# Five shared PSUM banks for products and side jobs, three for decays, and exponentials two units ahead

## What was changed

The decay banks go from two to three and the exponentials stand two units ahead in place of one. The six banks of products and side jobs become five, in one pool. A new step of the plan walks through all takes of a bank in order, estimates when each will have been read, and gives each take the bank that is free earliest; TensorE waits for the reader of the bank's last owner. The order of the work and the ticks stay.

```diff
-BANKS = 2
-EXP_LEAD = 1
-MAINS = 3
-SIDES = 3
+BANKS = 3
+EXP_LEAD = 2
+POOL = 5
...
+    def place_banks(self):
+
+        read = {"win": 0.2, "down": 0.25, "out": 0.25, "mean": 0.3, "msum": 0.1, "vsum": 0.1, "in": 0.9, "var": 0.9}
+        takes = []
+        for tick, jobs in enumerate(self.jobs_at):
+            n = self.product_at[tick]
+            product = []
+            if n is not None:
+                s, j = divmod(pair_of(n), 4)
+                if not is_up(n):
+                    free = self.tick_of[4 * (n // 4) + 1] + 1.35
+                else:
+                    free = tick + (2.35 if j else 1.55)
+                product = [(("product", n), free)]
+            side = []
+            for key in jobs:
+                side.append((key, tick + 1 + read.get(key[0], 0.6)))
+                if key[0] == "var" and key[1] in self.alone:
+                    side.append((("awake", key[1]), tick))
+            early = n is not None and n % FFN == 0
+            order = side + product if early else product + side
+            takes += [(tick + k / len(order), key, free) for k, (key, free) in enumerate(order)]
+        free_at, owner, turns = [0.0] * POOL, [None] * POOL, [0] * POOL
+        self.bank_of, self.owner_before, self.turn_of = {}, {}, {}
+        for now, key, free in takes:
+            k = min(range(POOL), key=lambda k: (free_at[k], k))
+            self.bank_of[key], self.owner_before[key] = k, owner[k]
+            if key[0] != "awake":
+                owner[k] = key
+            if key[0] not in ("awake", "product"):
+                turns[k] += 1
+                self.turn_of[key] = turns[k]
+            free_at[k] = free
...
-        main = [pb(f"main{k}") for k in range(MAINS)]
-        side = [pb(f"side{k}") for k in range(SIDES)]
+        banks = [pb(f"side{k}") for k in range(POOL)]
         decay = [pb(f"decay{k}") for k in range(BANKS)]
...
+            def wait_free(key):
+
+                owner = plan.owner_before[key]
+                if owner is None:
+                    return
+                if owner[0] != "product":
+                    wait_read(pe, owner)
+                    return
+                n = owner[1]
+                s, j = divmod(pair_of(n), 4)
+                if not is_up(n):
+                    pe.wait_ge(sem["gate_read"], 4 * s + j + 1)
+                elif j == 0:
+                    pe.wait_ge(sem["up_read"], 4 * s + 1)
+                else:
+                    pe.wait_ge(sem["compared"], 3 * s + j)
...
             def side_bank(key):
 
-                k = index[key]
-                if k >= SIDES:
-                    pe.wait_ge(sem[f"side_read_{k % SIDES}"], k // SIDES)
-                return side[k % SIDES]
+                wait_free(key)
+                return bank_of(key)
```

More of the change, by code:

```diff
@@ L174, in __init__ @@
         self.place_weights()
+        self.place_banks()
     def place_projections(self):
@@ L359, in build @@
             "skip_loaded_0", "skip_loaded_1", "bc_stored",
-            *(f"side_read_{k}" for k in range(SIDES)),
+            *(f"side_read_{k}" for k in range(POOL)),
             *(f"rows_loaded_{k}" for k in range(ROWS)),
@@ L380, in wait_read @@
         def wait_read(eng, key):
-            k = index[key]
-            eng.wait_ge(sem[f"side_read_{k % SIDES}"], k // SIDES + 1)
+            eng.wait_ge(sem[f"side_read_{plan.bank_of[key]}"], plan.turn_of[key])
         def conv_of(b, e):
@@ L420, in bank_of, with main @@
         def bank_of(key):
-            return side[index[key] % SIDES]
+            return banks[plan.bank_of[key]]
+        def main(n):
+            return banks[plan.bank_of["product", n]]
         def read_of(key):
-            return sem[f"side_read_{index[key] % SIDES}"]
+            return sem[f"side_read_{plan.bank_of[key]}"]
         def u_stores(b, e):
@@ L619, in _ @@
         def _(pe):
+            def wait_free(key):
[13 more added lines that the diff above has]
+                    pe.wait_ge(sem["compared"], 3 * s + j)
             def product(n):
                 i = n // FFN
[L623 to L630, removed]
+                wait_free(("product", n))
                 if i == 0:
@@ L638, in product @@
                         pe.wait_ge(sem["normed_ready"], KD * i + k + 1)
-                    nc.tensor.matmul(main[n % MAINS][:], hi[:, k, :], zhi[:, k, :], start=(k == 0), stop=False)
-                    nc.tensor.matmul(main[n % MAINS][:], hi[:, k, :], zlo[:, k, :], start=False, stop=False)
-                    mm = nc.tensor.matmul(main[n % MAINS][:], lo[:, k, :], zhi[:, k, :], start=False, stop=(k == KD - 1))
+                    nc.tensor.matmul(main(n)[:], hi[:, k, :], zhi[:, k, :], start=(k == 0), stop=False)
+                    nc.tensor.matmul(main(n)[:], hi[:, k, :], zlo[:, k, :], start=False, stop=False)
+                    mm = nc.tensor.matmul(main(n)[:], lo[:, k, :], zhi[:, k, :], start=False, stop=(k == KD - 1))
                 mm.then_inc(sem["product_ready"], 1)
             def side_bank(key):
-                k = index[key]
-                if k >= SIDES:
-                    pe.wait_ge(sem[f"side_read_{k % SIDES}"], k // SIDES)
-                return side[k % SIDES]
+                wait_free(key)
+                return bank_of(key)
             def quarters(key, x):
@@ L802, in keep_awake @@
             def keep_awake(i):
[L804 to L807, removed]
+                wait_free(("awake", i))
                 for _ in range(AWAKE):
-                    nc.tensor.matmul(main[n % MAINS][:], pick[:], sq[:, KD - 1, :], start=True, stop=True)
+                    nc.tensor.matmul(banks[plan.bank_of["awake", i]][:], pick[:], sq[:, KD - 1, :], start=True, stop=True)
             def run_side(key):
@@ L899, in silu @@
                     wait_job(act, ("down", s - 2, KD - 1))
-                nc.scalar.activation(h[s % 2][:, j, :], main[gate_of(pair) % MAINS][:], ACT.Silu).then_inc(sem["gate_read"], 1)
+                nc.scalar.activation(h[s % 2][:, j, :], main(gate_of(pair))[:], ACT.Silu).then_inc(sem["gate_read"], 1)
             def magnitude(pair):
@@ L910, in magnitude @@
                 if j:
-                    nc.scalar.activation(main[(gate_of(pair) + 2) % MAINS][:], h[s % 2][:, j, :], ACT.Abs).then_inc(sem["magnitude_ready"], 1)
+                    nc.scalar.activation(main(gate_of(pair) + 2)[:], h[s % 2][:, j, :], ACT.Abs).then_inc(sem["magnitude_ready"], 1)
                 if j < 3:
@@ L1200, in multiply @@
                 dve.wait_ge(sem["gate_read"], pair + 1)
-                nc.vector.tensor_tensor(h[s % 2][:, j, :], main[(gate_of(pair) + 2) % MAINS][:], h[s % 2][:, j, :],
+                nc.vector.tensor_tensor(h[s % 2][:, j, :], main(gate_of(pair) + 2)[:], h[s % 2][:, j, :],
                                         ALU.mult).then_inc(sem["up_read"], 1)
@@ L1212, in compare @@
                     dve.wait_ge(sem["selected"], 4 * COUNTED.index(s - 1) + 4)
-                nc.vector.tensor_tensor(cmp[:, first:first + j, :], ab[:, 0:j, :], main[(gate_of(pair) + 2) % MAINS][:].unsqueeze(1).broadcast_to([P, j, L]),
+                nc.vector.tensor_tensor(cmp[:, first:first + j, :], ab[:, 0:j, :], main(gate_of(pair) + 2)[:].unsqueeze(1).broadcast_to([P, j, L]),
                                         ALU.is_ge).then_inc(sem["compared"], 1)
```

## The program it belongs to

```
def ffn(x):            # used twice, 2048 inner features
    h = silu(x @ w_gate) * (x @ w_up)
    keep the two largest |h| of each four
    return h @ w_down

def ssm(x):            # E = 1024, N = 16
    u = silu(conv(xn @ W_in.T)); skip = xn @ W_skip.T
    delta = softplus(u @ Wd1.T @ Wd2.T + bd2)
    h_t = exp(delta_t * A) * h_(t-1) + (delta_t * u_t) * B_t     # per e, n
    y_t = sum_n h_t * C_t
    return ((y + u * W_D) * silu(skip)) @ W_out.T

x = x + 0.5 * ffn(norm(x)); x = x + ssm(norm(x)); x = x + 0.5 * ffn(norm(x))
```

## Baseline

| what | value |
|---|---|
| time, median of 3 runs | 3588.35 us (3585.91 to 3592.87) |
| the profiled execution, its own time | 3583.97 us |
| its span in the trace | 3582.0 us |
| TensorE (PE) busy | 3358.4 us, 94% |
| VectorE (DVE) busy | 3028.8 us, 85% |
| GpSimd (POOL) busy | 2598.5 us, 73% |
| ScalarE (ACT) busy | 2001.7 us, 56% |
| mean granted TensorE clock | 0.98 of full |

### Profiler output for the unedited kernel

One profiled execution on the slowest core, in us unless ns is written; L12 is line 12 of the kernel. 1 busy time (PEld: TensorE's weight loads), 2 busy tenths in 40 slices (PEclk: granted clock), 3 DMA queues, 4 the chain that ended last, 5 costly groups with the idle time before them and its releaser, 6 DMA issues. The chain is left out here.

```text
span 3582.0 us, 38967 instructions
## 1 busy us (share of the span) xinstructions
PE 3358.4 (94%) x11958; PEld 2126.1 (59%) x12020; DVE 3028.8 (85%) x3597; ACT 2001.7 (56%) x2760; POOL 2598.5 (73%) x1625
## 2 busy tenths in 40 slices
PE   8999999999999999999999999998979889988899
PEld 6775667556655665556655665555545555555567
DVE  5546998789999889989898899988998988999934
ACT  5546657557565665566555675555555566454422
POOL 1315876667877779868787789878888878989913
PEclk9999999999999999999999999999999989999999
DMA  9656566657656666466665675646646556545433
GB/s 361 218 188 194 171 211 214 212 177 223 211 182 215 199 222 211 158 211 214 185 210 179 203 229 177 217 147 210 222 125 211 169 179 220 189 146 190 138 124 115
DMA packets 243469, 696.44 MB, mean 194 GB/s; under 512 B 23536, under 2 KB 23792, under 8 KB 233584
## 3 DMA queue, kind: packets, MB, share of 16 engines
q1 hardware_dynamic: 173632, 559.72, 44.8%
q10 hardware_dynamic: 69632, 134.23, 14.2%
HBM read 619.94 MB, written 76.55 MB: 194 GB/s over the span
## 5 line engine op out<-in xcount | busy, mean ns | idle before, releaser
L1399 POOL TENSOR_TENSOR scan_in<-du,scan_rows 128x512 f32<-128x512 f32 x1024 | 1316.1, 1298 | 685.0 <-DVE decay L1273 595.1
L1273 DVE TENSOR_TENSOR_SCAN decay<-decay,scan_in 128x512 f32<-128x512 f32 x1024 | 1251.7, 1222 | 143.0 <-ACT decay L875 134.4
L875 ACT ACTIVATE decay<-delta,small 128x512 f32<-128x512 f32 x1024 | 699.1, 688 | 958.4 <-DVE scan_out L1283 952.1
L1412 POOL TENSOR_TENSOR y<-y,scan_out 128x1024 f32<-128x1024 f32 x512 | 1226.3, 2395 | 0.6 <-DVE scan_out L1283 0.6
L639 PE MATMUL main<-zhi,wunit 128*128 128x512 f32 x2048 | 910.0, 444 | 55.5 <-DVE cmp L1213 33.1
L641 PE MATMUL main<-zhi,wunit 128*128 128x512 f32 x2048 | 818.7, 400 | 0.0
L640 PE MATMUL main<-zlo,wunit 128*128 128x512 f32 x2048 | 817.4, 399 | 0.0
L731 PE MATMUL side<-h,wdown 128*128 128x512 f32 x1760 | 798.4, 597 | 18.0 <-ACT sq L1002 6.8
L1283 DVE TENSOR_TENSOR scan_out<-decay,scan_rows 128x512 f32<-128x512 f32 x1024 | 702.4, 686 | 27.6 <-POOL y L1412 2.1
L731 PEld LDWEIGHTS side<-h,wdown 128*128 128x128 f32 x1760 | 333.4, 191 | 384.5 <-issue 348.4
L862 ACT ACT_TABLE_LOAD x407 | 522.2, 1283 | 7.1
(11 more groups left out here) (109 smaller groups left out, 2862.5 us busy)
## 6 DMA issues: line engine op xcount, KB each, us to landing
wunit<-hl_dram SPq DMA_DIRECT2D x480, 512.0 KB, 4.4
scan_rows<-bc_dram ACTq DMA_DIRECT2D x256, 512.0 KB, 5.6
wdown<-down_w_dram SPq DMA_DIRECT2D x256, 256.0 KB, 3.2
wmam<-mam_dram SPq DMA_DIRECT2D x128, 512.0 KB, 4.0
hl_dram<-wunit SPq DMA_DIRECT2D x32, 512.0 KB, 5.3
skip_dram<-skb SPq DMA_DIRECT2D x64, 256.0 KB, 4.3
delta<-skip_dram SPq DMA_DIRECT2D x16, 1024.0 KB, 7.3
wmam<-wout_dram SPq DMA_DIRECT2D x32, 512.0 KB, 4.3
```

What stands on the lines that cost most here:

```text
L875: nc.scalar.activation(decay[u % BANKS][:], delta[:, e, :], ACT.Exp, scale=aneg[:, e * N + n:e * N + n + 1]).then_inc(sem["decay_ready"], 1)
L1273: nc.vector.tensor_tensor_scan(decay[u % BANKS][:], decay[u % BANKS][:], db[u % INPUTS][:], 0.0, ALU.mult, ALU.add).then_inc(sem["state_re ...
L1399: nc.gpsimd.tensor_tensor(db[u % INPUTS][:], du[:, e, :], rows[m % ROWS][:, 0, :], ALU.mult).then_inc(sem["input_ready"], 1)
L1412: nc.gpsimd.tensor_tensor(y[:, e:e + 2, :], y[:, e:e + 2, :], scan_out[:, k:k + 2, :], ALU.add).then_inc(sem["sum_ready"], 1)
```

## A guess before measuring

TensorE and VectorE were taken to alternate as the limit: TensorE from 900 to 1350 us, waiting on VectorE's late-freed banks from 2250 to 3150 us. 3588 - 45 (35 waits, 10 clock) + 15 = 3558 us, 8 in 10 between 3515 and 3600.

## Timing with the edit

Run time went down by 1.7%.

The changed kernel takes 3527.23 us, median of five runs (3525.57 to 3530.42), against 3588.35 us for the kernel before: a ratio of 0.9831, 95% interval 0.9820 to 0.9842, or about 61 us less. The range of the prediction holds it; the gain is twice the 30 us that were forecast.

What follows compares the result with a forecast made beforehand.

Steps and rivals of the forecast that it cites:

- 80 to 110 us of VectorE's waits for the exponential go: At ScalarE's table switches: a third decay bank and lead of two remove 80 to 110 of VectorE's 134.4 us of waits.
- Only the waits between 1350 and 3150 us lie on the path, 35 us: Between 1350 and 3150 us, where TensorE has some 5% idle, shorter exponential waits save 35 us; before, next to nothing.
- 10 us for a clock that falls less often: On TensorE, whose clock fell to 0.94 and 0.96 from 2250 to 3150 us: 10 us saved by fewer clock falls.
- Five banks in place of six cost 15 us: Products and side jobs lose one of six banks: 15 us of new bank waits, despite some ease for side lines.
- The other side: five banks tie TensorE to VectorE where it is 98% busy, 3610 us: In stretches with TensorE 98% busy, 3% of about 1800 us is lost, ending near 3610 us; slower given 0.22.

## Looking back

### Why the prediction was right in its direction and half in its size

The main cause of the 61 us is that VectorE no longer runs out of exponentials at ScalarE's table switches, and that the bank for it was taken from a pool that is cheaper than fixed turns. With two decay banks and a lead of one put back in the changed kernel, the time was 3575.44 us and the wait for the exponential 132.9 us in place of 16.5 us: 46 us of the gain hang on the third decay bank and the lead. The other 14 us are the pool of five. These 14 us are a difference: with two decay banks as before and all six other banks in one planned pool, the kernel was 40 us faster than before, and taking the sixth bank out of that pool cost 25 us.

So the forecast missed by 31 us almost wholly in one term: 15 us were counted as the price of the sixth bank, where pooling and the lost bank together gained 14 us. The other two terms, 35 us of waits and 10 us of clock, came to the right sum, 45 us forecast and 46 us measured, but by luck: the waits gave less and the clock more than was counted.

- *80 to 110 us of VectorE's waits for the exponential go.* Right in mechanism, slightly under: from 134.4 to 16.5 us, 118 us. The third bank alone, with the exponentials one unit ahead, left 71.6 us, and that kernel took 3542.57 us; the second unit of lead took most of the rest and another 15 us of time.

- *Only the waits between 1350 and 3150 us lie on the path, 35 us.* This step failed in its place and in its size. TensorE's share of 98% between 900 and 1350 us was taken for a floor. The first 320 of the 1024 scan units took 1035.5 us with two decay banks and a lead of one put back, with TensorE busy for 98% of it, and 1024.5 us in the changed kernel: 11 us, 4.7 us of them idle time of TensorE. The next 320 units gave 8.6 us and the last 384 gave 24.3 us. In all 26.1 us of TensorE's idle time went, in place of 35. Most of that are waits of TensorE until VectorE has added a result to the residual stream (the rows with `res_r`), which fell from 44.6 to 25.3 us. VectorE's own wait for the exponential fell by 116 us between these two kernels, and 46 us came out in the time. Of the rest, 36 us stand in four waits of VectorE for TensorE's results that grew, and 13 us in its wait for ScalarE's part of the convolution.

- *10 us for a clock that falls less often.* Mis-sized: TensorE's busy time for the same matmuls fell by 20.9 us between the kernel with two decay banks in the pool of five and the changed kernel, while the mean granted clock rose from 0.980 to 0.987. As an estimate from these means, 71 us of clock were lost in a span of 3570.6 us and 46 us in one of 3523.6 us, 25 us apart, so the clock can account for the 20.9 us. One case in the kernel before shows what a long wait can bring with it. TensorE waits 6.02 us until VectorE has read a bank for the convolution, and then works 5.5 us at half the clock. Its first matmul behind the wait, then windows, kernel before (length, then busy us and instructions of TensorE, its weight loads, VectorE, ScalarE and GpSimd, then the granted clock and DMA):

```profile
2499.07 0.80 PE L746 MATMUL side<-xhi,wmam 128*128 128x512 f32 x1 [6.02 <-DVE cv L1304]
```

```profile
2493.00:2499.10 6.10, 0.08 (x2) 0.03 (x1) 3.97 (x6) 2.05 (x3) 4.13 (x3) 0.93 0.95 248
2499.10:2504.60 5.50, 5.50 (x13) 4.35 (x14) 5.50 (x8) 1.98 (x3) 4.37 (x3) 0.50 0.35 132
2504.60:2511.00 6.40, 6.40 (x28) 4.61 (x28) 4.72 (x7) 4.22 (x6) 5.38 (x4) 0.96 0.86 275
```

  Thirteen matmuls in 5.5 us, then 28 in 6.4 us: with the half clock counted as half lost, the 6.02 us came to some 8.8 us. The Trainium skill, "TensorE: Matmul & The Clock Gate", section "What's actually happening", names the two levels, 1.2 and 2.4 GHz; the granted 0.50 and 1.00 here agree with it.

- *Five banks in place of six cost 15 us.* This step failed in its sign. It named the ease for side jobs that take a bank which a product left, but counted only the bank that is lost, which costs 25 us, and nothing for what fixed turns cost already. With three banks each in fixed turns a job must wait for the reader of the job three before it, however late that one is, even where another bank has been read. When six banks were chosen by the plan but kept in two classes of three, the time was that of before (ratio 1.0009); in one pool of six it fell by 40 us, and TensorE's waits for the comparison and the convolution fell from 88.5 to 31.4 us. With flat estimates in that pool only 11 us of gain were left. So both are needed: crossing between the classes, and estimates that tell late readers (the comparison, the convolution) from early ones.

- *The other side: five banks tie TensorE to VectorE where it is 98% busy, 3610 us.* It did not happen with the planned pool. It does happen when five banks turn over in fixed order, two for products and three for side jobs: 3824.09 us, with 268.0 us of TensorE's waits for the comparison.

That matmuls should turn through several banks so that the reading of one overlaps the next is what the Trainium skill says ("Perfetto Trace Analysis", section "Matmuls"). The kernel with only two banks for products agrees: it was 235 us slower, with 268.0 us of TensorE's waits for the comparison. The pools here show in addition that sharing the banks in a planned order is worth 40 us at the same number of banks.

What stays open: in the profiled executions, the account of TensorE's time for the pool of six with two decay banks covers 29 us of its 40, since the spans of the two profiled executions differ by only that (3582.0 and 3552.8 us; the second one took 3554.59 us, 7 us over its median). Nor was a third decay bank tried beside three banks for products and two for side jobs in fixed turns.

### What to carry to other kernels

Where jobs with quick and slow readers share a scarce buffer, give each the buffer that will be free first, by a plan with an estimate for each kind of reader; fixed turns make every job wait for the slowest reader a fixed number of jobs ago. A buffer so saved can go where an engine that switches tables feeds another in small units. Hold as many units ready as the other engine consumes during one switch out and back (here 3.7 us, two units), and move the lead together with the number of buffers: the third bank alone removed about half of the wait. When a trade gives up a buffer, price also what the present order of turns costs. A busy share of 98% is no floor: look at what ends the other 2%.

### What was not expected of the hardware

A wait of TensorE can cost more than its length: in one case the granted clock was 0.50 for 5.5 us after 6.02 us in which TensorE waited. Against the kernel with two decay banks in the pool of five, the changed kernel's mean clock of 0.987 in place of 0.980 goes with 20.9 us less busy time for the same matmuls. And a switch of ScalarE's tables cost the load alone, 1.28 us, at 375 of 407 loads: the next activation started within 0.1 us of its end.
